# Two layers on eight cores: a quarter of the shared expert moved behind the expert blocks, and eight row buffers for twelve

## The edit

The last quarter of the shared expert (ws1 and ws3 with silu and product) is done between output groups 15 and 16 instead of ahead of the expert blocks. Its bf16 weights are stored to DRAM while they are still in SBUF, and loaded again to another place near the end of the expert blocks. The output groups use PSUM banks 4 to 7 instead of 0 to 3. The reloaded weights take the room of four of the twelve gather buffers, which leaves eight.

```diff
--- before.py
+++ after.py
@@ -138,6 +138,8 @@
     w2c = nc.dram_tensor("w2c", [E1 * 128, 4096], BF16, kind="Internal").ap()
     cwb = nc.dram_tensor("cwb", [128, 8192], BF16, kind="Internal").ap()
     ws2b = nc.dram_tensor("ws2b", [128, 8192], BF16, kind="Internal").ap()
+    ws1b = nc.dram_tensor("ws1b", [128, 8192], BF16, kind="Internal").ap()
+    ws3b = nc.dram_tensor("ws3b", [128, 8192], BF16, kind="Internal").ap()
     xa_sp = nc.dram_tensor("xa_sp", [128, 4096], BF16, kind="Internal").ap()
     m_sp = nc.dram_tensor("m_sp", [128, 2048], BF16, kind="Internal").ap()
     w0_sp = nc.dram_tensor("w0_sp", [128, 1024], F32, kind="Internal").ap()
@@ -284,8 +286,10 @@
 
         CW = at("CW", O_WD + 72 * KB, [128, 8, 1024])
         WS2 = at("WS2", O_WD, [128, 8, 1024])
-        NYG = 12
-        YG = [at(f"YG{i}", O_WD + (24 + 4 * i) * KB, [128, D], F32) for i in range(NYG)]
+        WS1B = at("WS1B", O_WD + 24 * KB, [128, 8, 1024])
+        WS3B = at("WS3B", O_WD + 48 * KB, [128, 8, 1024])
+        NYG = 8
+        YG = [at(f"YG{i}", O_WD + (16 + 24 * (i // 2) + 4 * (i % 2)) * KB, [128, D], F32) for i in range(NYG)]
         NXT = 4
         XT = [at(f"XT{i}", OB + 4 * KB * i, [128, D], F32) for i in range(NXT)]
         CB = at("CB", OB + 26 * KB, [128, D], F32)
@@ -386,6 +390,8 @@
         ew13_in = [sem(f"expert_w1_w3_in{i}") for i in range(NS)]
         ew2_in = [sem(f"expert_w2_in{i}") for i in range(NS)]
         outw_cast = sem("output_weights_cast")
+        shw_out = sem("shared_weights_stored")
+        shw_in = sem("shared_weights_in_again")
         xr_in = [sem(f"block_rows_in{i}") for i in range(NXR)]
         rt_full = sem("block_rows_transposed_in_psum")
         rt_ready = sem("block_rows_transposed")
@@ -475,6 +481,11 @@
             for i in range(2):
                 sync.wait_ge(*x1_out[i].val(14 + i))
                 sync.wait_ge(*xn_out[i].val(14 + i))
+            for nm, src, dst in (("ws1", WS1, ws1b), ("ws3", WS3, ws3b)):
+                sync.wait_ge(*w_in[nm].val(0))
+                sync.dma_start(out=dst, in_=src[:, :, :].rearrange("p a b -> p (a b)")
+                               ).then_inc(*shw_out.inc(0, 16))
+            sync.wait_ge(*shw_out.val(0))
             for p in range(NP):
                 b = (p % NS) * SL + p // NS
                 for dh in range(2):
@@ -492,6 +503,14 @@
                     sync.wait_ge(*ey_full.val(2 * p + 1))
                     sync.dma_start(out=WS2[:, :, :].rearrange("p a b -> p (a b)"), in_=ws2b
                                    ).then_inc(*w_in["outw"].inc(0, 16))
+                if p == NP - 2:
+                    sync.wait_ge(*ey_full.val(2 * p + 1))
+                    sync.dma_start(out=WS1B[:, :, :].rearrange("p a b -> p (a b)"), in_=ws1b
+                                   ).then_inc(*shw_in.inc(0, 16))
+                if p == NP - 1:
+                    sync.wait_ge(*ey_full.val(2 * p + 1))
+                    sync.dma_start(out=WS3B[:, :, :].rearrange("p a b -> p (a b)"), in_=ws3b
+                                   ).then_inc(*shw_in.inc(0, 16))
             sync.wait_ge(*rt_full.val(NP - 1))
             sync.wait_ge(*e3_full.val(NP - 1))
             for i in range(NXT):
@@ -660,7 +679,8 @@
             pool.wait_ge(*h_ready.val(7))
             load_w13(pool, 3)
             load_w2(pool, 3)
-            pool.wait_ge(*s3_full.val((3, 7)))
+            pool.wait_ge(*s3_full.val((2, 7)))
+            pool.wait_ge(*shw_out.val(0))
             load_w13(pool, 2)
             load_w2(pool, 2)
             for p in range(NP):
@@ -794,7 +814,7 @@
                 if n == 3:
                     act.wait_ge(*g1_v.val("shift"))
                     act.activation(SC[:, :, :], SC[:, :, :], AF.Exp).then_inc(*g1_s.inc("exp"))
-            for tb in range(NTB):
+            def shared_silu(tb):
                 for ic in range(8):
                     n = 8 * tb + ic
                     act.wait_ge(*s1_full.val((tb, ic)))
@@ -802,7 +822,12 @@
                         act.wait_ge(*sa_ready.val(n - 3))
                     elif n == 0:
                         act.wait_ge(*x1_out[1].val(15))
+                    if n == 24:
+                        act.wait_ge(*ey_full.val(2 * NP - 1))
                     act.activation(SS[n % 3][:, :], PS[n % 2][:, :], AF.Silu).then_inc(*ss_ready.inc(n))
+
+            for tb in range(3):
+                shared_silu(tb)
 
             def rows_transposed(p):
                 act.wait_ge(*rt_full.val(p))
@@ -813,6 +838,7 @@
                 act.copy(XRT[p % 2][:, :, :], pb(0).rearrange("p (c t) -> p c t", c=8, t=128)
                          ).then_inc(*rt_ready.inc(p))
 
+            act.wait_ge(*shw_out.val(0))
             rows_transposed(0)
             for p in range(NP + 1):
                 if p < NP:
@@ -829,6 +855,8 @@
                              ).then_inc(*at_ready.inc(p - 1))
                 if p + 1 < NP:
                     rows_transposed(p + 1)
+            shared_silu(3)
+
         def silu_unit(act, i, k):
             n = 2 * i + k
             act.wait_ge(*(d1_full if k else c1_full).val(i))
@@ -1164,11 +1192,15 @@
             pe.wait_ge(*w_in["ws3"].val(0))
             for n in range(27, 32):
                 pe.wait_ge(*v_ready.val(XB_ORDER[n]))
-            for tb in range(NTB):
-                shared(pe, tb)
+            for tb in range(3):
+                shared(pe, tb, WS1, WS3)
             experts(pe)
             pe.wait_ge(*w_in["outw"].val(0))
-            for n in range(32):
+            for n in range(16):
+                out1(pe, n)
+            pe.wait_ge(*shw_in.val(0))
+            shared(pe, 3, WS1B, WS3B)
+            for n in range(16, 32):
                 out1(pe, n)
 
         def token_of_rows(pe):
@@ -1181,21 +1213,25 @@
                                   start=k + i == 0, stop=k == 3 and i == NT - 1)
             m.then_inc(*inv_full.inc(0))
 
-        def shared(pe, tb):
+        def shared(pe, tb, w1, w3):
             for ic in range(8):
                 n = 8 * tb + ic
                 if n == 5:
                     token_of_rows(pe)
+                if n == 24:
+                    pe.wait_ge(*rt_ready.val(NP - 1))
+                    pe.wait_ge(*es_ready.val(NP - 1))
+                    pe.wait_ge(*ea_ready.val(NP - 1))
                 if n >= 2:
                     pe.wait_ge(*ss_ready.val(n - 2))
                 for dc in range(8):
-                    m = pe.matmul(PS[ic % 2][:, :], lhsT=WS1[:, dc, ic * 128:(ic + 1) * 128],
+                    m = pe.matmul(PS[ic % 2][:, :], lhsT=w1[:, dc, ic * 128:(ic + 1) * 128],
                                   rhs=XNT[:, dc, tb * 512:(tb + 1) * 512], start=dc == 0, stop=dc == 7)
                 m.then_inc(*s1_full.inc((tb, ic)))
                 if n >= 2:
                     pe.wait_ge(*sa_ready.val(n - 2))
                 for dc in range(8):
-                    m = pe.matmul(PS[2 + ic % 2][:, :], lhsT=WS3[:, dc, ic * 128:(ic + 1) * 128],
+                    m = pe.matmul(PS[2 + ic % 2][:, :], lhsT=w3[:, dc, ic * 128:(ic + 1) * 128],
                                   rhs=XNT[:, dc, tb * 512:(tb + 1) * 512], start=dc == 0, stop=dc == 7)
                 m.then_inc(*s3_full.inc((tb, ic)))
 
@@ -1205,7 +1241,7 @@
                 if p >= 1:
                     pe.wait_ge(*rt_ready.val(p - 1))
                 else:
-                    pe.wait_ge(*ss_ready.val(31))
+                    pe.wait_ge(*ss_ready.val(23))
                 for dc in range(8):
                     m = pe.transpose(pb(0)[:, dc * 128:(dc + 1) * 128], XR[p % NXR][:, dc * 128:(dc + 1) * 128],
                                      identb[:, :])
@@ -1219,7 +1255,7 @@
                 m.then_inc(*full.inc(p))
 
             rows_transposed(0)
-            pe.wait_ge(*sa_ready.val(31))
+            pe.wait_ge(*sa_ready.val(23))
             for p in range(NP + 1):
                 if p < NP:
                     pe.wait_ge(*ew13_in[p % NS].val(p))
@@ -1259,14 +1295,15 @@
             if n >= 4:
                 pe.wait_ge(*p_v.val(((n - 4) // 2, f"p{n % 2}")))
             else:
-                pe.wait_ge(*rt_ready.val(NP - 1))
-                pe.wait_ge(*es_ready.val(NP - 1))
-                pe.wait_ge(*ea_ready.val(NP - 1))
+                pe.wait_ge(*at_ready.val(NP - 1))
+                pe.wait_ge(*ey_ready.val(2 * NP - 1))
+            if i >= 12:
+                pe.wait_ge(*sa_ready.val(31))
             for ec in range(8):
-                pe.matmul(PS[n % 4][:, :], lhsT=H1[:, ec, i * 128:(i + 1) * 128],
+                pe.matmul(PS[4 + n % 4][:, :], lhsT=H1[:, ec, i * 128:(i + 1) * 128],
                           rhs=CW[:, ec, dh * 512:(dh + 1) * 512], start=ec == 0, stop=False)
             for ic in range(8):
-                m = pe.matmul(PS[n % 4][:, :], lhsT=SHA[i // 4][:, ic, (i % 4) * 128:(i % 4 + 1) * 128],
```

(8 more changed lines are left out.)

## What the kernel has to compute

```python
def _L1_ffn_ref(x, gate_w, w1, w2, w3, ws1, ws2, ws3):
    xt = x.reshape(-1, DIM)
    weights, indices = _gate(xt, gate_w)          # top 4 of 16 experts
    c = jnp.zeros((T, N_EXPERTS), dtype=xt.dtype)
    c = c.at[jnp.arange(T)[:, None], indices].add(weights)
    h1 = jnp.einsum('td,edi->tei', xt, w1)
    h3 = jnp.einsum('td,edi->tei', xt, w3)
    a = jax.nn.silu(h1) * h3
    y = jnp.einsum('tei,eid,te->td', a, w2, c)
    z = jax.nn.silu(xt @ ws1) * (xt @ ws3) @ ws2  # the shared expert
    return (y + z).reshape(shape)
...
    x = x + _L1_attn_ref(xn, ...) + _L1_ffn_ref(xn, ...)
```

## The kernel as it stood

| what | value |
|---|---|
| time, median of 3 runs | 1986.74 us (1985.58 to 2086.63) |
| the profiled execution: its time, its span | 1991.62 us, 1990.0 us |
| spans of the eight cores | 1950.4 to 1990.0 us |
| TensorE busy | 1804.2 us (91%) |
| VectorE busy | 940.8 us (47%) |
| ScalarE, GpSimd busy | 452.5 us (23%), 412.2 us (21%) |
| moved by DMA | 346.48 MB, mean 174 GB/s |
| the chain that ended last | PE 69%, DMA 18%, DVE 7%, issue 3% |

### Its profile

How to read it: one execution, slowest core, us unless ns; L and a number is a source line. 1 busy time by engine, 2 the same in 40 slices (tenths; PEclk the granted TensorE clock), 3 DMA queues, 4 the chain that set the end, 5 groups by cost and what they waited for, 6 DMA issues and landing times.

```text
span 1990.0 us, 28654 instructions; the slowest of 8 cores (1950.4 to 1990.0 us)
## 1 busy us (share of the span) xinstructions
PE 1804.2 (91%) x9404; PEld 848.6 (43%) x9404; DVE 940.8 (47%) x1446; ACT 452.5 (23%) x721; POOL 412.2 (21%) x474
## 2 busy tenths in 40 slices
PE   3596999999999989999999997999899999998874
PEld 2342444444434434444434443445455455553331
DVE  3663555555552135555552178513233333332877
ACT  1521112222212122222212142123233233331000
POOL 0100001100000000000000011314454445442542
PEclk9798999999999999999999998999999999999997
DMA  7979566699966558999946599427877869577997
GB/s 182 202 126 156 178 147 124 106 130 129 130 128 132 135 120 128 131 131 130 129 88 146 132 143 110 164 103 226 290 213 240 263 199 253 181 275 235 330 324 278
DMA packets 103566, 346.48 MB, mean 174 GB/s; under 512 B 28352, under 2 KB 28608, under 8 KB 92928
## 3 DMA queue, kind: packets, MB, share of 16 engines
q0 software_dynamic: 60944, 233.28, 61.1%
q1 hardware_dynamic: 42480, 111.37, 16.2%
HBM read 577.48 MB, written 127.40 MB: 354 GB/s over the span
## 4 chain that ended last, share of the span: by engine, by line
PE 69%; DMA 18%; DVE 7%; issue 3%; ACT 2%; DVEq 0%; SPq 0%; ACTq 0%; POOLq 0%
PE PS L1020 18%; PE PS L1217 12%; PE PS L1096 10%; PE PS L1253 6%; DMA STR<-st 4%; DMA YG<-ysd,POS 4%; DMA XS<-x 3%; DMA ysd<-YB 3%; PE PS L1198 3%; PE PS L1192 3%; PE PS L1036 2%; PE PS L1022 2%; PE PS L1029 2%; DVE XT L1738 2%; PE PS L912 2%
## 5 line engine op out<-in xcount | busy, mean ns | idle before, releaser
L1020 PE MATMUL PS<-XNT,STR 128*128 128x512 bf16 x2048 | 485.7, 380 | 8.8 <-DMA STR<-st 5.5
L1217 PE MATMUL PS<-EW,XRT 128*128 128x512 bf16 x1264 | 300.6, 381 | 1.7 <-ACT XRT L813 1.3
L1020 PEld LDWEIGHTS PS<-XNT,STR 128*128 128x128 bf16 x2048 | 197.3, 98 | 240.4 <-issue 18.0
L1474 DVE TENSOR_TENSOR AR<-PS,SR 128x512 bf16<-128x512 f32 x256 | 176.2, 688 | 250.7 <-ACT SR L840 239.6
L840 ACT ACTIVATE SR<-PS 128x512 bf16<-128x512 f32 x256 | 139.5, 594 | 503.3 <-PE PS L1022 495.4
L1096 PE MATMUL PS<-WD,ACTT 128*128 128x512 bf16 x1024 | 229.0, 382 | 0.0
L1217 PEld LDWEIGHTS PS<-EW,XRT 128*128 128x128 bf16 x1264 | 120.9, 98 | 134.2 <-issue 5.8
L1578 DVE TENSOR_TENSOR EA<-PS,ES 128x512 bf16<-128x512 f32 x79 | 54.6, 692 | 244.5 <-PE PS L1217 244.5
L1253 PE MATMUL PS<-EW,EAT 128*128 128x512 bf16 x632 | 151.5, 382 | 12.4 <-DVE YB L1586 11.3
L599 POOL DMA_DIRECT2D STR<-st x61 | 32.5, 533 | 573.0 <-PE PS L1036 573.0
L1096 PEld LDWEIGHTS PS<-WD,ACTT 128*128 128x128 bf16 x1024 | 99.9, 98 | 120.2 <-issue 4.6
(11 more groups left out here) (213 smaller groups left out, 1956.7 us busy)
## 6 DMA issues: line engine op xcount, KB each, us to landing
ysd<-YB SPq DMA_DIRECT2D x158, 256.0 KB
STR<-st POOLq DMA_DIRECT2D x64, 608.0 KB, 9.6
w13c<-w POOLq DMA_DIRECT2D x32, 1024.0 KB, 17.8
XS<-x SPq DMA_DIRECT2D x32, 512.0 KB, 10.8
w2c<-w POOLq DMA_DIRECT2D x16, 1024.0 KB, 16.4
WD<-wd POOLq DMA_DIRECT2D x16, 512.0 KB, 10.3
x1p<-XS SPq DMA_DIRECT2D x16, 512.0 KB, 5.2
XST<-x1p SPq DMA_DIRECT2D x16, 512.0 KB, 3.7
```

The source lines that it names most:

```text
L1020: pe.matmul(bank[:, :], lhsT=w[:, k * 1024 + dc * 128:k * 1024 + (dc + 1) * 128], rhs=XNT[:, dc, tok], start=dc == 0, stop=False)
L1217: m = pe.matmul(PS[bank][:, :], lhsT=XRT[p % 2][:, dc, :], rhs=w[:, lo + dc * 512:lo + (dc + 1) * 512], start=dc == 0, stop=dc == 7)
L1474: vec.tensor_tensor(AR[n % 4][:, :], PS[2 + i % 2][:, :], SR[n % 3][:, :], OP.mult).then_inc(*a_ready.inc(n))
```

## Expected

TensorE was taken to set the pace until the last expert block, then VectorE and the DMA engines. Terms -27.7 + 5.5 + 24.3 + 5 = +7, less some 3 to 6 for ready tiles; forecast 1990 us, range 1970 to 2020.

## On the chip

Change in run time: +0.43%.

| | before | after |
|---|---|---|
| median, 20 runs each | 1992.53 us (1977.52 to 2181.17) | 1997.82 us (1990.29 to 2254.98) |
| ratio | | 1.0043, 95% interval 1.0025 to 1.0061 |
| the profiled execution: its time, its span | 1991.62 us, 1990.0 us | 1999.63 us, 1998.1 us |
| spans of the eight cores | 1950.4 to 1990.0 us | 1962.6 to 1998.1 us |
| moved by DMA | 346.48 MB | 354.87 MB |

The longest times of both kernels are disturbed runs, which the ratio leaves out. The changed kernel is 0.43% slower, some 8.5 us.

A forecast was written before the change was run, and what follows sets the result against it.

The forecast's parts named there:

- The reload: Last stage: reloading the shared weights adds 4.2 MB, 13 us at 326 GB/s, about half ahead of the bias: 5 us.
- the pause: Around the late quarter: VectorE gets 5.5 us of products and waits 20.8 plus 3.5 us; ready tiles return 3 to 6.
- The expert blocks start and end 27.7 us earlier: Early stage: without the shared expert's last quarter, expert blocks start and should end 27.7 us earlier, near 1790 instead of 1817.
- A wait of 10.94 us for the third slot's weights stays: Before the expert blocks: the 10.94 us wait remains, because that load still begins when the last early quarter ends.
- Eight buffers, not twelve, let the DMA engines run dry in the pause: Last stage: eight buffers hold two tiles of gathered rows, twelve would hold three, so DMA runs dry for part of it.
- The sum: Whole kernel: -27.7 + 5.5 + 24.3 + 5 = +7 us; two tiles lying ready take back some 3 to 6 us.
- The way to 1972 us: Strongest way to a faster time: queues stay full, the tail is transfers alone, -27.7 + 13 of reload, near 1972 us.

## Afterwards

### Why the prediction was right, and which term was too small

The main cause of the outcome: the 27.7 us of TensorE work left the early stage in full and came back in the last stage as two costs that add. The reload of the shared weights takes 17 us there, since the DMA engines are already full, and the pause around the late quarter takes 20 us: VectorE waits for TensorE for most of it, and the DMA engines stand still for part of it, since no gather is issued until VectorE frees a buffer (GpSimd's longest wait for that was 31.7 us). Without the reloads (the late quarter multiplying by what lay in that memory) and with the quarter spread out between the output tiles, the kernel took 1952.43 us, ratio 0.9860 (0.9823 to 0.9898) to the kernel before; of 1980.97 us, what the kernel before took beside it, that is 27.7 us less (20 to 35 by the interval), all of what the earlier start had won. The reload is worth 201.0 - 183.9 = 17.1 us with the pause and 181.4 - 164.4 = 17.0 without it, the pause 201.0 - 181.4 = 19.6 and 183.9 - 164.4 = 19.5 (means over eight cores of the time from the last expert matmul to the last bias addition). The ratios of the times, 1.0043 as changed, 0.9970 without the reloads, 0.9955 spread out and 0.9860 with both, give 14 and 19 us for the reload and 17 and 22 for the pause, each uncertain by an estimated 5 to 10 us from the intervals of the ratios: the same picture, less sharp.

- **The expert blocks start and end 27.7 us earlier.** Right: the first expert matmul of the slowest core started at 1308.6 us in place of 1336.3, and the last 27.1 us earlier. In the mean of the cores both came 31.5 us earlier, of which 3.7 us are a difference between the two executions ahead of the change (the shared expert began at 1199.4 for 1203.1 us) and 27.8 the missing quarter; the blocks themselves took 467.4 us in both.
- **A wait of 10.94 us for the third slot's weights stays.** A misreading without effect. The chain of waits lists that transfer from 1335.27 us, but TensorE began the expert blocks at 1336.3 and idled 0.4 us for it; a transfer on the chain is not a wait of that length by itself.
- **The pause: 5.5 us of products and 24.3 of waiting, less 3 to 6 for rows that lie ready.** The mechanism was right, the size somewhat high: the additions took 20.0 us more in the mean. In the slowest core they took 21.0 more: the products 5.4 us, and VectorE waited 17.6 us in the shared blocks and 5.8 around the output groups, 23.4 for the 24.3 forecast. What was too small is what comes back: its wait for gathered rows fell from 11.9 to 2.3 us, 9.6 in place of 3 to 6. TensorE waited 12.2 us at shared block 2, and the DMA share was 0.04 for 15 us. With the blocks spread out the additions took 140.8 us, as without any late quarter (141.9): the products cost nothing that can be seen once nobody waits, since VectorE had idle time between tiles. In the slowest core its wait for gathered rows was 11.9 us before and 4.3 with the blocks spread out.
- **The reload: 5 us, about half of it ahead of the bias.** This is the term that was mis-sized. From the last expert matmul to the first bias addition it took 14.1 us more in the slowest core and 16.1 in the mean, and the whole reload costs 17. The prediction had written down itself that the DMA engines have no slack (share 0.96 to 0.99) and that 4.2 MB are 13 us, and then counted only what stood ahead of one small load. With the bias issued ahead of the reloads the wait went from 39.1 to 22.5 us and the additions from 161.9 to 175.1, and the time did not move (1.0043 both ways): in this full stage the bytes counted, wherever they stood in the queue. In the Trainium skill, page "Trainium Kernel Development and Optimization", section "Key Constraints", DMAs of all issuing engines run on the same 16 DMA engines and interleave; by that the SyncE reload should slow the gathers that GpSimd issues, and the trace agrees, with VectorE's wait for gathered rows up from 2.3 to 13.4 us when the reload goes beside them.
- **Eight buffers, not twelve, let the DMA engines run dry in the pause.** They did run dry, but nothing shows the count of buffers as a cost: with ten the ratio was 1.0053 (1.0035 to 1.0072), VectorE had waited only 2.3 us for gathered rows with eight, and without the reloads and with the quarter spread out eight buffers gave 164.4 us from the last expert matmul to the last bias addition, where twelve had given 164.9 in the kernel before. Twelve beside the late quarter were not run.
- **The sum.** It was +7 less 3 to 6, so +1 to +4, against some +8.5 measured. In the slowest core the parts were -27.1 for the earlier end of the expert blocks, +14.1 in the wait (38.6 us for 24.5) and +21.0 in the additions (161.3 us for 140.3), which is +8.0, beside spans that lie 8.1 us apart. The reload, at 5 us for a measured 17, was 12 us too small; the pause, at 24 to 27 us for a measured 20, was 4 to 7 us too large. The two errors have opposite signs and cancelled in part, and that share of the agreement is luck. 1990 us was forecast and 1997.82 measured, inside the range of 1970 to 2020 and within 2% as said.
- **The way to 1972 us, in which the queues stay full through the pause.** It was to give 14.7 us against the 1986.74 us of the kernel before, a ratio of 0.9926. Spreading the blocks out removed the stop of the DMA engines and gave 0.9955 (0.9925 to 0.9984), 8.9 us of 1980.60: a gain, but a smaller one, since the reload costs more than the 13 us put there.

### What to carry to other kernels

Work that is moved to where an engine "has slack" also brings its loads and its partners' waits there: price all of the bytes at the rate of a stage whose DMA share is near 1, and don't expect a new order in the queue to give them back. Where two engines pass work to each other through two or three buffers, put the added work in pieces of one buffer's size between the old ones: the same quarter cost 20 us as a block and nothing that could be seen when spread out. When a wait disappears and the time stays, look for the next wait of the same engine before calling the wait harmless: the sum of both parts is the thing to compare.

### What the runs showed of the hardware

- With all eight cores at work a core's DMA engines moved 384 GB/s over 28 us of the pause's first part, at a share of 1.01, and 326 GB/s at 0.99 in the busy part of the kernel before: the same full share stands for rates that lie 18% apart. The Trainium skill, page "HBM Reference", section "Specifications (TRN2)", gives some 358 GB/s per core when both cores of a pair stream. The 326 agrees with it and the 384 lies above, over those 28 us; whether the other core of the pair streamed at that moment is not shown.
- A load of 512 KB took 17.5 us from issue to landing at the start of the last stage, and 31.3 with the 4.2 MB of the reloads issued ahead of it, in the same core.
- TensorE's granted clock was 1.00, the 2.4 GHz level, where it did shared blocks back to back, and 0.76 over the 28 us in which it was busy for 15.85 and waited 12.2 us in one piece. In that stretch its first group of eight matmuls after the wait shows 3.57 us, where a later one shows 1.89:

```profile
1897.54 3.57 PE L1234 MATMUL PS<-XNT,WS3B 128*128 128x512 bf16 x8 [12.15 <-DVE XNT L1751]
...
1903.27 1.89 PE L1234 MATMUL PS<-XNT,WS3B 128*128 128x512 bf16 x8
```
